# Queries and keys projected with features on partitions, and a second product fed by chunks

### What does this kernel compute?

```python
scale = t_emb @ w_scale;  offset = t_emb @ w_offset     # one row for each sequence
h = layer_norm(x) * scale + offset
q = rotary_pos_emb(heads(h @ wq / sqrt(128)))
k = rotary_pos_emb(heads(h @ wk))
v = heads(h @ wv)
a = softmax(einsum('bhik,bhjk->bhij', q, k))
x = x + merge(einsum('bhij,bhjv->bhiv', a, v)) @ wo
return x + gelu(layer_norm(x, mlp_ln_scale) @ w1) @ w2
```

### What does the change do?

In steps 1 to 6 the weights are now the stationary operand, so q and k come out with features on partitions and are never transposed. VectorE multiplies them by the cosines, ScalarE copies each group of 32 rows to its partner's rows (four copies for each of q and k), and GpSimd multiplies by the sines and adds. Steps 0 and 7 keep the old way. `down` is issued chunk by chunk as the gelus come, VectorE takes the statistics of all x, and the order of every engine's program is new.

```diff
+            def cosine_products(m, j):                       # VectorE
+                ...
+                nc.vector.tensor_tensor(cos_f[j][:, :].rearrange("p (b l) -> p b l", l=SEQ),
+                                        bank_qk[:, ST_TOKENS * j:ST_TOKENS * (j + 1)].rearrange("p (b l) -> p b l", l=SEQ),
+                                        rope_f_sb[:, 0, j:j + 1, :].to_broadcast([P, ST_BATCHES, SEQ]),
+                                        ALU.mult).then_inc(s_cos[j], 1)
+            def copy_partners(m, j):                         # ScalarE
+                act.wait_ge(s_cos[j], done_f(m))
+                after(act, s_sin[j], done_f(m) - 1)
+                for g in range(GROUPS):
+                    to, at = SEQ * g, SEQ * (g ^ 1)
+                    nc.scalar.activation(swap_f[j][to:to + SEQ, :], bank_qk[at:at + SEQ, ST_TOKENS * j:ST_TOKENS * (j + 1)],
+                                         ACT.Copy).then_inc(s_swap[j], 1)
+            def rotate_f(m, j):                              # GpSimd
+                ...
+                nc.gpsimd.tensor_tensor(sin_f[j][:, :].rearrange("p (b l) -> p b l", l=SEQ),
+                                    swap_f[j][:, :].rearrange("p (b l) -> p b l", l=SEQ),
+                                    rope_f_sb[:, 1, j:j + 1, :].to_broadcast([P, ST_BATCHES, SEQ]),
+                                    ALU.mult).then_inc(s_sin[j], 1)
+                ...
+                nc.gpsimd.tensor_tensor((qT, kT)[j][m % 2][:, :], cos_f[j][:, :], sin_f[j][:, :],
+                                    ALU.add).then_inc(s_rotT[j], 1)
+            def project_qk_f(m):                             # TensorE
+                pe.wait_ge(s_hT, done(m))
+                for j in (1, 0):
+                    nc.tensor.matmul(bank_qk[:, ST_TOKENS * j:ST_TOKENS * (j + 1)], wqk_sb[:, P * j:P * (j + 1)],
+                                     hT[m % 2][:, :], start=True, stop=True).then_inc(s_qk, 2)
-            def down(m, lo=0, hi=ST):
-                pe.wait_ge(b_g, chunks_done(m, hi))
+            def down(m, c, lo=0, hi=ST):
+                ...
                 for t in range(lo, hi):
-                    for c in range(CHUNKS):
-                        last = nc.tensor.matmul(bank_o[:, DIM * t:DIM * (t + 1)],
-                                                gelu[m % 2][:, c, P * t:P * (t + 1)], w2_sb[:, c, :],
-                                                start=(c == 0), stop=(c == CHUNKS - 1))
-                last.then_inc(b_o, hi - lo)
+                    last = nc.tensor.matmul(bank_o[:, DIM * t:DIM * (t + 1)], gelu[m % 2][:, c, P * t:P * (t + 1)],
+                                            w2_sb[:, c, :], start=(c == 0 and t == lo),
+                                            stop=(c == CHUNKS - 1 and t == hi - 1))
+                if c == CHUNKS - 1:
+                    last.then_inc(b_o, hi - lo)
...
-            transpose_qk(5)
...
-            down(2)
...
+            project_qk_f(5)
...
+            down(2, 0)
+            down(2, 1)
+            pe.wait_ge(s_swap[0], GROUPS * done_f(5))
+            weigh(4, 0)
+            pe.wait_ge(s_swap[1], GROUPS * done_f(5))
+            weigh(4, 1)
```

More of the change, by code:

```diff
@@ L67, in build @@
         rope_sb = sb("rope_sb", [P, 2, K_ROWS])
+        rope_f_sb = sb("rope_f_sb", [P, 2, 2, SEQ])
+        cos_f = [sb(f"cos_f{j}", [P, ST_TOKENS]) for j in range(2)]
+        swap_f = [sb(f"swap_f{j}", [P, ST_TOKENS]) for j in range(2)]
+        sin_f = [sb(f"sin_f{j}", [P, ST_TOKENS]) for j in range(2)]
         table_sb = sb("table_sb", [P, 8 * STEPS])
@@ L161, in build @@
         s_kT = sem("kT_ready")
+        s_rope_f = sem("rope_by_feature_loaded")
+        s_cos = [sem(f"{n}_cosine_products_ready") for n in "qk"]
+        s_swap = [sem(f"{n}_partners_copied") for n in "qk"]
+        s_sin = [sem(f"{n}_sine_products_ready") for n in "qk"]
+        s_rotT = [sem(f"{n}T_rotated") for n in "qk"]
         s_spread = [[[sem(f"k_spread{u}_slots{g}_landed{i}") for i in range(PAIRS if SPLIT else 1)]
@@ L203, in parts_of, with done_t, done_f, wait_qT @@
             return range(lo // 2, hi // 2) if m in SPLIT else (0,)
+        def done_t(m, hi=ST):
+            return ST * sum(n not in FEATURE_MAJOR for n in range(m)) + (hi if m >= 0 and m not in FEATURE_MAJOR else 0)
+        def done_f(m):
+            return sum(n in FEATURE_MAJOR for n in range(m + 1))
+        def wait_qT(engine, m, hi):
+            if m in FEATURE_MAJOR:
+                engine.wait_ge(s_rotT[0], done_f(m))
+            else:
+                engine.wait_ge(s_qT, done_t(m, hi))
+        def wait_kT(engine, m, hi):
+            if m in FEATURE_MAJOR:
+                engine.wait_ge(s_rotT[1], done_f(m))
+            else:
+                engine.wait_ge(s_kT, done_t(m, hi))
         def landed(m, i):
@@ L434, in normalise_dve, with evict_v_dve @@
                 last.then_inc(s_xn, hi - lo)
[L436 to L440, removed]
+            def evict_v_dve(m, lo=0, hi=ST):
+                u = m % 2
+                dve.wait_ge(s_v, done(m, hi))
+                if m == 0:
+                    dve.wait_ge(s_vones, 1)
+                after(dve, s_vp, done(m, lo))
+                for i in parts_of(m - 2, lo, hi):
+                    after(dve, s_vd[u][i], landed(m - 2, i))
+                nc.vector.tensor_copy(
+                    v_pad[u][:, lo:hi, :, 0:HEAD_DIM].rearrange("p t h d -> p (t h) d"),
+                    bank_o[:, cols(lo, hi)].rearrange("p (n d) -> p n d", d=HEAD_DIM)).then_inc(s_vp, hi - lo)
             def add_offset_dve(m, lo=0, hi=ST):
@@ L456, in rotate_add_dve, with mlp_normalise_dve @@
                 at = slice(2 * DIM * lo, 2 * DIM * hi)
-                dve.wait_ge(s_rope, done(m, hi))
-                after(dve, s_rot, done(m, lo))
-                after(dve, s_qkT, done(m - 1, hi))
+                dve.wait_ge(s_rope, done_t(m, hi))
+                after(dve, s_rot, done_t(m, lo))
+                after(dve, s_qkT, done_t(m - 1, hi))
                 nc.vector.tensor_tensor(qk_rot[:, at], rope_a[:, at], rope_b[:, at], ALU.add).then_inc(s_rot, hi - lo)
+            def mlp_normalise_dve(m, lo=0, hi=ST):
+                dve.wait_ge(b_rstd, done(m, hi))
+                after(dve, b_n, done(m, lo))
+                after(dve, b_nT_ps, done(m - 1, hi))
+                for t in range(lo, hi):
+                    last = nc.vector.tensor_scalar(xn2[:, t, :], x1_sb[:, ST * m + t, :], negm[:, t:t + 1],
+                                                   rstd[:, t:t + 1], ALU.add, ALU.mult)
+                last.then_inc(b_n, hi - lo)
             set_constants()
             set_warm()
-            zero_k_dve(0, 1)
[L465 to L469, removed]
+            zero_v_dve(0)
+            x_statistics(0, 0, 2)
+            x_statistics(0, 2, 4)
+            x_aggregate(0, 0, 2)
+            x_aggregate(0, 2, 4)
+            zero_k_dve(0, 1)
+            copy_modulation()
             x_statistics(1)
-            copy_modulation()
+            modulate(0, 0, 2)
             x_aggregate(1)
-            modulate(0, 0, 2)
-            normalise_dve(0, 2, 4)
+            x_statistics(2)
+            modulate(0, 2, 4)
+            x_aggregate(2)
             dve.wait_ge(s_mod, 2)
-            add_offset_dve(0, 0, 2)
-            modulate(0, 2, 4)
             add_offset_dve(0, 2, 4)
@@ L484, in _ @@
             add_offset_dve(1)
-            rotate_products(1)
+            x_statistics(5)
+            x_statistics(4)
+            x_statistics(3)
+            x_aggregate(3)
+            cosine_products(1, 0)
+            cosine_products(1, 1)
+            x_statistics(6)
+            x_aggregate(4)
+            evict_v_dve(0, 2, 4)
+            modulate(2)
             shift(0, 0)
             shift(0, 1)
-            modulate(2)
             transpose_exp(0, 0)
-            transpose_exp(0, 1)
+            x_aggregate(5)
+            x_statistics(7, 0, 2)
             modulate(3)
             divide(0, 0)
+            transpose_exp(0, 1)
             transpose_y(0, 0, 2)
+            shift(1, 1)
             divide(0, 1)
+            shift(1, 0)
             transpose_y(0, 2, 4)
@@ L498, in _ @@
             norm_aggregate(0, 0, 2)
-            shift(1, 0)
-            rotate_products(2)
-            shift(1, 1)
+            cosine_products(2, 1)
+            x_aggregate(7, 0, 2)
+            transpose_exp(1, 1)
+            residual(0, 2, 4)
+            cosine_products(2, 0)
+            norm_statistics(0, 2, 4)
+            x_statistics(7, 2, 4)
+            norm_aggregate(0, 2, 4)
             transpose_exp(1, 0)
[L503 to L506, removed]
+            x_aggregate(6)
+            divide(1, 1)
             divide(1, 0)
-            divide(1, 1)
+            modulate(4)
+            mlp_normalise_dve(0, 2, 4)
             transpose_y(1)
-            modulate(4)
-            rotate_products(3)
+            cosine_products(3, 1)
```

(277 more changed lines are left out.)

387 lines of the change are left out of this document (158 added, 229 removed).

### Where does the old version spend its time?

How to read it: one execution, slowest core, us unless ns; L and a number is a source line. 1 busy time by engine, 2 the same in 40 slices (tenths; PEclk the granted TensorE clock), 3 DMA queues, 4 the chain that set the end, 5 groups by cost and what they waited for, 6 DMA issues and landing times.

```text
span 168.7 us, 5729 instructions
## 1 busy us (share of the span) xinstructions
PE 142.9 (85%) x2206; PEld 108.8 (65%) x2206; DVE 131.1 (78%) x246; ACT 87.9 (52%) x216; POOL 88.4 (52%) x168
## 2 busy tenths in 40 slices
PE   0478855877798999599999999999999987898983
PEld 0267634655686777368975977688479646757972
DVE  6966499779989897866799997999899887775111
ACT  3291357523666579518456738651772835173430
POOL 8699879894859923439569500940048005215100
PEclk9999999999999999969999999999999999999999
DMA  4992122220012111222110013225000332002101
GB/s 136 276 287 63 31 59 50 67 53 21 0 35 66 39 31 35 82 59 66 31 44 4 8 51 81 63 72 126 4 0 19 99 86 58 10 4 62 48 26 50
DMA packets 17786, 10.13 MB, mean 60 GB/s; under 512 B 2528, under 2 KB 16864, under 8 KB 17760
## 3 DMA queue, kind: packets, MB, share of 16 engines
q1 hardware_dynamic: 16688, 9.12, 20.2%
q10 hardware_dynamic: 1072, 0.66, 1.4%
HBM read 3.21 MB, written 2.10 MB: 31 GB/s over the span
## 4 chain that ended last, share of the span: by engine, by line
PE 55%; issue 10%; DMA 8%; DVE 7%; POOL 6%; SPq 4%; ACTq 4%; ACT 4%; POOLq 0%; DVEq 0%
PE bank_s L1054 14%; PE bank_o L1061 14%; PE bank_s L1016 7%; DMA k_spread<-kT 7%; SPq L236 4%; PE bank_qk L1034 4%; ACTq L797 4%; PE bank_o L994 3%; PE bank_qk L1004 3%; PE bank_qk L987 3%; PE bank_t L1041 3%; POOL qk_rot L671 2%; DVE neg_max L369 2%; DMA x_sb<-x_in 2%; DVE shifted L372 2%
## 5 line engine op out<-in xcount | busy, mean ns | idle before, releaser
L1054 PE MATMUL bank_s<-nT,w1s_sb 128*128 128x512 f32 (+1 forms) x80 | 33.0, 526 | 1.9 <-ACT nT L829 1.7
L1061 PE MATMUL bank_o<-w_sb,gelu 128*128 128x128 f32 x256 | 30.5, 276 | 0.6 <-ACT gelu L835 0.6
L1061 PEld LDWEIGHTS bank_o<-w_sb,gelu 128*128 128x128 f32 x256 | 29.4, 192 | 1.9 <-DVE x_sb L423 1.0
L835 ACT ACTIVATE gelu<-bank_s 128x512 f32<-128x512 f32 (+1 forms) x40 | 19.9, 511 | 19.8 <-PE bank_s L1054 19.4
L671 POOL TENSOR_TENSOR qk_rot<-rope_a,rope_b 128x1024 f32<-128x1024 f32 (+1 forms) x9 | 18.0, 1997 | 20.4 <-issue 13.1
L1016 PE MATMUL bank_s<-k_spread,qT 64*32 64x256 f32 x512 | 17.5, 385 | 7.5 <-DMA k_spread<-kT 7.5
L823 ACT ACTIVATE expd<-shifted 128x1024 f32<-128x1024 f32 x16 | 16.9, 1056 | 12.4 <-DVE shifted L372 12.4
L369 DVE TENSOR_REDUCE neg_max<-bank_s 128x32 f32<-128x1024 f32 x16 | 19.4, 1213 | 4.0 <-PE bank_s L1016 3.9
L379 DVE STREAM_TRANSPOSE eT<-expd 128x1024 f32<-128x1024 f32 x16 | 19.5, 1232 | 2.1 <-ACT expd L823 2.1
L372 DVE TENSOR_TENSOR shifted<-bank_s,neg_max 128x1024 f32<-128x1024 f32 x16 | 19.6, 1225 | 1.9 <-DVE neg_max L369 0.5
L1054 PEld LDWEIGHTS bank_s<-nT,w1s_sb 128*128 128x128 f32 x80 | 13.5, 190 | 7.6 <-issue 6.8
(11 more groups left out here) (72 smaller groups left out, 244.0 us busy)
## 6 DMA issues: line engine op xcount, KB each, us to landing
x_sb<-x_in SPq DMA_DIRECT2D x7, 256.0 KB, 4.9
v_diag<-v_pad SPq DMA_DIRECT2D x24, 72.0 KB, 2.1
block_out<-x_sb SPq DMA_DIRECT2D x6, 256.0 KB, 2.5
k_spread<-kT SPq DMA_DIRECT2D x40, 32.0 KB, 1.9
v_diag<-v_pad SPq DMA_DIRECT2D x16, 36.0 KB, 2.3
w_sb<-w_in SPq DMA_DIRECT2D x2, 256.0 KB, 3.8
block_out<-x_sb SPq DMA_DIRECT2D x4, 128.0 KB, 1.8
k_spread<-kT SPq DMA_DIRECT2D x20, 16.0 KB, 1.9
```

Of the source, the lines that this page charges most:

```text
L835: nc.scalar.activation(gelu[m % 2][:, c, cols(lo, hi)], bank_s[:, c, cols(lo, hi)], ACT.Gelu_apprx_tanh).then_inc(b_g, hi - lo)
L1054: nc.tensor.matmul(bank_s[:, c, cols(lo, hi)], w1s_sb[:, P * c:P * (c + 1)], nT[:, cols(lo, hi)], start=True, stop=True).then_inc(b_h, hi ...
L1061: last = nc.tensor.matmul(bank_o[:, DIM * t:DIM * (t + 1)], gelu[m % 2][:, c, P * t:P * (t + 1)], w2_sb[:, c, :], start=(c == 0), stop=(c ...
```

### What were the times without the change?

| what | value |
|---|---|
| median of 3 runs | 168.59 us (168.13 to 169.99) |
| the profiled execution's own time | 170.47 us |
| its span in the profile | 168.7 us |
| busy: TensorE, VectorE, ScalarE, GpSimd | 142.9, 131.1, 87.9, 88.4 us |

### What did the forecast say?

It took TensorE as the bound from 72.6 to 130 us, and its waits for keys before 72 us. Terms: 168.6 - 2.6 (transposes) - 1.5 (tail) - 2 (first 72 us) = 162.5 us, range 156 to 169.

### What happened to the run time?

The edit saved 3.4% of the run time.

| | before | after |
|---|---|---|
| median | 168.59 us (3 runs, 168.13 to 169.99; a fourth took 173.41) | 163.08 us (4 runs, 162.84 to 163.39) |
| span in the profile | 168.7 us | 161.3 us |
| busy: TensorE, VectorE, ScalarE, GpSimd | 142.9, 131.1, 87.9, 88.4 us | 139.6, 131.3, 100.7, 95.6 us |

The change is faster by 5.5 us: the ratio is 0.9656, 95% interval 0.9585 to 0.9728. The execution profiled before (170.47 us) lay 1.9 us above the median, so the two traces differ by more (7.4 us) than the medians.

What follows compares the result with a forecast made beforehand.

Steps and rivals of the forecast that it cites:

- The end: Kernel's tail: by chunks only a quarter of the last product has to stand behind the last gelu, about 1.5 us less.
- The transposes of steps 4 to 6: Removed transposes in TensorE's solid stretch, 72.6 to 130 us: 2.6 us of the 5.2 us in all, counted in full.
- The first 72 us: Early stretch, where TensorE waits for keys: key latency falls slightly as transposes and evictions leave it, 2 us allowed.
- The way that the prediction named for a loss: ScalarE's eight copies a step delay attention products, exponentials and gelus: about 171 us; chance 0.14 of slower by over 1%.
- The engines' sums: Whole kernel: VectorE loses 8.2, gains 10.3 us; ScalarE loses about 23, gains 28; GpSimd some 2 us more a step.

### Why the total was right and its three terms were not

The main cause of the gain is that TensorE hardly waits any more at the end, because the second MLP product comes in chunks of 0.89 us, placed by the new order ahead of the points where TensorE would wait: after 130 us it stood idle for 0.1 us, against 4.2 in the kernel before. With the product whole in steps 5 to 7 and all else as changed, it waited 5.1 us there, and the kernel took 169.07 us against 163.08, so that the whole gain was gone. Chunks and order act together: the chunks alone, in the old order, gained between nothing and 2.5 us.

- **The end: right in direction, mis-sized.** The prediction gave 1.5 us, for the quarter of the last product that has to stand behind the last gelu. The matmuls behind the last gelu went from 2.2 to 1.3 us, 0.9 us less, and TensorE's idle time after 130 us fell by 4.1 us in all. The waits of the kernel before there were 1.9 us for the last keys, 1.0 for the eviction of normalised tokens, 0.6 for a residual and 0.6 for the last gelu. They stood in its trace and should have been added up. The wait for keys is gone also with the product whole in steps 5 to 7, or in every step, so the new order or projection removed it, and not the chunks; which of the two stays open.
- **The transposes of steps 4 to 6: too large.** The prediction took all 2.6 us of them, as TensorE had no slack there. Put back as idle work in these steps, they had cost 1.3 us by the logits of step 5; the median rose by 3.4 us, the rest by a knock-on (a gap within a group of logits, and late keys). In the change itself TensorE did 3.3 us less work behind 130 us, but about 1.7 of that is a stretch of the trace before at the lower clock, so some 1.6 us are left. The stretch did not stay solid: from 74 to 130 us TensorE now stood idle for 1.8 us, 0.8 of it for the copies and 0.7 for a gelu.
- **The first 72 us: wrong.** The prediction allowed 2 us, because keys would come sooner without transposes and evictions. At 74 us TensorE had been busy for 56.90 us instead of 55.34, but 16 more of its matmuls are idle filler (24 against 8, by 0.2 us and more each). Of the other products it was ahead by 32 matmuls of logits and 8 of v, and behind by 4 of `hidden` and 4 of `down`, about 2 us either way, so nothing was gained. The copies took the gain: with one copy in place of four, which leaves out the exchange of partners, the kernel took 159.06 us, 4.0 us less, 2.6 of it by the last logits of step 3. The way that the prediction named for a loss, half a microsecond exposed in each of six steps, was in fact at work.
- **The engines' sums: VectorE right, the others too small.** VectorE stayed at 131 us, as the prediction said. ScalarE rose by 12.8 us where the terms named gave 5. One of them is mis-sized: the sums of x that left it were taken at 23 us by adding up operations that overlap, but four tiles took 2.45 us in the trace before, an estimate of 15 us for 24. GpSimd's products took 1.277 us each instead of about 1.05, so that its four operations a step take 5.1 us in place of one of 2.36.
- **What the prediction left out: the order as a condition.** It treated the projection as work removed. With the projection alone put into the old order the kernel took 224.89 us, 33% more than the kernel before, because GpSimd waited 60.9 us for the copies and TensorE 40.0 us for the normalisation behind the rotation. The Trainium skill, in PSUM — Partial Sum Buffer, section Engine vs sequencer instructions, says that the queues of ScalarE, VectorE and GpSimd are strictly first in, first out; these two waits agree.

A total of 162.5 us against 163.08 was thus luck: 2 us that were not gained early and about 1 us of transposes too many were made up by an end that gave 2.6 us more than its term. Two things stay open. The old projection was not run in the new order, so it is not shown how much the projection is worth there, all in all. And the new order was made for chunks, so the 6.0 us that their loss cost are not what they would gain over the best order for a whole product.

### What carries over to other kernels?

Add up TensorE's waits in the last stretch and look for a product that can be cut into independent pieces: placed ahead of the waits, pieces of 0.89 us were worth 6.0 us here, in an order made for them, while the same pieces in a row at the old place were worth between nothing and 2.5 us. When work moves from one engine to another, check what now stands behind it in that engine's program, for the same projection that is part of a gain in one order cost 33% in another. And a small insertion is judged by where the trace first departs, not by the median alone: 2.6 us of transposes put back in steps 1 to 3 cost 0.3 us by 107 us, and the other 2.4 in unrelated places. Look at the clock of both traces before subtracting them, too: 1.7 of the 7.4 us between these two were a stretch of the trace before at the lower clock.

### What was not expected of the hardware?

- **A copy of 32 rows costs as much as one of 128.** The partner copies (32x512) took 588 ns, the old evictions (128x512) 592 ns, so four copies of quarters are four times the price. ScalarE: Activation LUTs in the Trainium skill, section What ACT_TABLE_LOAD costs, gives 186 ns and 0.833 ns an element for a tile of 128 partitions, with scale and bias as immediates (the copies set neither); with 512 elements that is an estimate of 0.61 us, and the 0.59 us measured at both sizes is near it.
- **More idle filler did not hold the clock.** The kernel after has 24 filler matmuls up to 74 us, the kernel before 8. In the kernel after TensorE was busy for 4.58 of the 8 us from 20 to 28 us, and in the next 8 us the granted clock was 0.57, that is mostly at the lower of its two levels, 1.2 GHz. The logits of step 1 (64 matmuls) took 3.67 us there, and 1.96 us at the full clock with eight transposes put back in each of steps 1 to 3:

```profile
20.00:28.00 8.00, 4.58 (x130) 2.95 (x116) 7.89 (x19) 5.76 (x9) 7.41 (x11) 1.00 0.18 46
28.00:36.00 8.00, 6.34 (x166) 4.12 (x156) 6.59 (x11) 2.46 (x3) 7.28 (x12) 0.57 0.14 36
```
